# Sorting edges: GpSimd's scatters are put under a condition on the number of steps that hold edges

## The diff under test

Counting now rounds the largest number of edges up to steps of eight columns, not below one turn (`sort_steps`), and gets the number of turns from it. GpSimd reads the number of steps and issues the eight scatters of a step only where the step's number is below it; it still waits for the place of every step. The other engines do all steps of all turns, as before. The waits at the end of the sort count the scatters of each buffer by steps.

```diff
@@ count_edges, VectorE
-            own.link(dve.tensor_scalar(most[0:1, :], most[0:1, :], 1.0, float(SORT_COLS - 1), ALU.max, ALU.add))
+            own.link(dve.tensor_scalar(most[0:1, :], most[0:1, :], float(SORT_COLS - LANES + 1), float(LANES - 1),
+                                       ALU.max, ALU.add))
+            own.link(dve.tensor_copy(m["sort_steps"][0:1, :], most[0:1, :]))
+            own.link(dve.tensor_scalar(m["sort_steps"][0:1, :], m["sort_steps"][0:1, :], LANES.bit_length() - 1,
+                                       None, ALU.arith_shift_right))
+            own.link(dve.tensor_scalar(most[0:1, :], m["sort_steps"][0:1, :], float(SORT_COLS // LANES - 1), None,
+                                       ALU.add))
             own.link(dve.tensor_copy(m["sort_turns"][0:1, :], most[0:1, :]))
-            own.link(dve.tensor_scalar(m["sort_turns"][0:1, :], m["sort_turns"][0:1, :], SORT_COLS.bit_length() - 1,
-                                       None, ALU.arith_shift_right))
+            own.link(dve.tensor_scalar(m["sort_turns"][0:1, :], m["sort_turns"][0:1, :],
+                                       (SORT_COLS // LANES).bit_length() - 1, None, ALU.arith_shift_right))
@@ sort_edges, GpSimd
             used = pool.value_load(m["sort_turns"][0:1, 0:1], min_val=1, max_val=TURNS)
+            steps = pool.value_load(m["sort_steps"][0:1, 0:1], min_val=UN, max_val=STEPS)
...
                     pool.wait_ge(place_ready, i * UN + k + 1)
                     pool.nop(nofuse=True)
-                    for l in range(LANES):
-                        pool.indirect_dma_start(
...
+                    with pool.If(i * UN + k < steps):
+                        for l in range(LANES):
+                            pool.indirect_dma_start(
...
+                        pool.nop(nofuse=True)
             more_turns(pool, used, TURNS, turn)
             for q in range(SRC_BUFS):
-                pool.wait_ge(scattered[q], used * (16 * LANES * (UN // SRC_BUFS)))
+                pool.wait_ge(scattered[q], ((steps + (UN - 1 - q)) // UN) * (16 * LANES))
                 pool.nop(nofuse=True)
```

More of the change, by code:

```diff
@@ L161, in build @@
         turns_used = sb("turns_used", [P, 1], I32)
+        sort_steps = sb("sort_steps", [P, 1], I32)
         width, width_inv, width_shift, width_gap = (
@@ L840, in turn @@
                     pool.nop(nofuse=True)
-                    for l in range(LANES):
-                        pool.indirect_dma_start(
[L843 to L846, removed]
+                    with pool.If(i * UN + k < steps):
+                        for l in range(LANES):
+                            pool.indirect_dma_start(
+                                out=m["sorted_src"],
+                                out_offset=bass.IndirectOffsetOnAxis(ap=place[:, q, l:l + 1], axis=0),
+                                in_=moved[:, q, l:l + 1], in_offset=None,
+                                bounds_check=EDGES - 1, oob_is_err=False).then_inc(scattered[q], 16)
+                        pool.nop(nofuse=True)
             more_turns(pool, used, TURNS, turn)
             for q in range(SRC_BUFS):
-                pool.wait_ge(scattered[q], used * (16 * LANES * (UN // SRC_BUFS)))
+                pool.wait_ge(scattered[q], ((steps + (UN - 1 - q)) // UN) * (16 * LANES))
                 pool.nop(nofuse=True)
```

## The computation

```python
# 'edge_index': randint(ks[6], (2, N_EDGES), 0, 16 * 2048, jnp.int32), N_EDGES = 524288
M = 64 * 128                                  # 8192 nodes
src = jnp.concatenate([edge_index[0], loops])
dst = jnp.concatenate([edge_index[1], loops])
e = jax.nn.leaky_relu(a_src[src] + a_dst[dst], negative_slope=0.2)
e_max = jax.ops.segment_max(e, dst, num_segments=M)
ee = jnp.exp(e - e_max[dst])
denom = jax.ops.segment_sum(ee, dst, num_segments=M)
alpha = ee / (denom[dst] + 1e-16)
agg = jax.ops.segment_sum(h[src] * alpha[:, :, None], dst, num_segments=M)
```

## The kernel as it stood

| what | us |
|---|---|
| median of three runs (13974.77 to 13976.17) | 13975.56 |
| the profiled execution's own time | 13929.33 |
| its span in the trace | 13927.5 |
| GpSimd busy, share of the span | 10063.9 (72%) |
| VectorE busy, share of the span | 8608.6 (62%) |
| the scatters of the sort, GpSimd busy | 1113.6 |

### One profiled run, no edit

The page is one execution under the profiler, slowest core; times in us unless marked ns, Lnnn a source line. Parts: engine busy times, 40 slices in busy tenths (PEclk is TensorE's granted clock), DMA queues, the critical chain, the costliest instruction groups (busy, mean ns, idle before and its releaser), DMA issues.

```text
span 13927.5 us, 237533 instructions
## 1 busy us (share of the span) xinstructions
PE 9255.5 (66%) x66479; PEld 8202.0 (59%) x66479; DVE 8608.6 (62%) x34439; ACT 5542.5 (40%) x15103; POOL 10063.9 (72%) x10520
## 2 busy tenths in 40 slices
PE   2566520001777777777887787787777787777785
PEld 1455520001577777777776777777767777777775
DVE  9666643334666666666666666666666666666663
ACT  0233300001444544444444444444444444444442
POOL 0677777775577777777777777777777777777777
PEclk9777755555788888888888888888888888888887
DMA  5000012221233333333333333333333333333333
GB/s 213 10 7 6 6 36 23 23 23 20 74 109 111 109 110 110 109 109 111 109 110 109 110 109 109 111 109 110 109 109 109 110 109 109 109 109 109 111 108 100
DMA packets 584717, 1256.44 MB, mean 90 GB/s; under 512 B 207145, under 2 KB 309050, under 8 KB 574652
## 3 DMA queue, kind: packets, MB, share of 16 engines
q0 software_dynamic: 466976, 1089.02, 29.1%
q1 hardware_dynamic: 107132, 140.66, 2.9%
q10 hardware_dynamic: 9504, 12.98, 0.3%
HBM read 1153.16 MB, written 88.80 MB: 89 GB/s over the span
## 4 chain that ended last, share of the span: by engine, by line
POOL 25%; PE 19%; issue 14%; DVE 11%; ACT 3%; DMA 3%; DVEq 0%; POOLq 0%; ACTq 0%; PEldq 0%
POOL ring L1367 25%; PE kT_ps L1526 5%; PE v_ps L1527 5%; DMA ring<-in_memory,index 3%; DVE diag L2111 1%; PE wide L1391 1%; PE wide L1400 1%; PE wide L1383 1%; ACT diag L1730 1%; PE wide L1507 1%; PE wide L1417 1%; DVE vals_i L2037 1%; DVE rest L2036 1%; PE wide L1418 1%; PE wide L1419 1%
## 5 line engine op out<-in xcount | busy, mean ns | idle before, releaser
L1367 POOL DMA_INDIRECT ring<-in_memory,index x8192 | 7815.6, 954 | 2669.9 <-issue 2415.3
L1526 PE MATMUL kT_ps<-diag,ring 128*128 128x128 f32 x16384 | 3699.2, 313 | 692.1 <-DMA ring<-in_memory,index 682.0
L1527 PE MATMUL v_ps<-ring,diag 128*128 128x128 f32 x16384 | 3631.5, 308 | 0.0
L1526 PEld LDWEIGHTS kT_ps<-diag,ring 128*128 128x128 f32 x16384 | 2954.4, 225 | 795.9 <-issue 662.8
L1527 PEld LDWEIGHTS v_ps<-ring,diag 128*128 128x128 f32 x16384 | 2948.7, 225 | 0.0
L842 POOL DMA_INDIRECT sorted_src<-moved,place x1120 | 1113.6, 994 | 704.0 <-DVE place L754 377.8
L931 POOL DMA_INDIRECT rows<-node_table,index x1056 | 998.1, 945 | 341.4 <-issue 331.7
L1730 ACT ACTIVATE diag<-ident,mem_w 128x128 f32<-128x128 f32 x4096 | 1244.6, 386 | 0.0
L2111 DVE TENSOR_SCALAR diag<-ident,mem_w 128x128 f32<-128x128 f32 x4096 | 876.1, 303 | 199.0 <-PE v_ps L1527 157.6
L1011 PE MATMUL ends_ps<-ident,ends 128*32 128x128 f32 x3 | 0.8, 411 | 1401.3 <-DVEq L1167 1401.3
L1011 PEld LDWEIGHTS ends_ps<-ident,ends 128*32 128x32 f32 x3 | 0.3, 120 | 1401.7 <-DVEq L1167 1401.6
(11 more groups left out here) (470 smaller groups left out, 20428.7 us busy)
## 6 DMA issues: line engine op xcount, KB each, us to landing
ring<-in_memory,index POOLq DMA_INDIRECT x8192
running<-zero_row SPq DMA_DIRECT2D x48, 1024.0 KB, 26.3
routed<-in_route_wr SPq DMA_DIRECT2D x128, 257.0 KB
sorted_src<-moved,place POOLq DMA_INDIRECT x1120, 2.1
rows<-node_table,index POOLq DMA_INDIRECT x1056, 2.9
segment_first<-zero_row SPq DMA_DIRECT2D x16, 1024.0 KB, 17.9
running<-state ACTq DMA_DIRECT2D x66, 192.0 KB, 2.2
adjT<-in_adjT SPq DMA_DIRECT2D x128, 64.0 KB, 1.9
```

What stands on the lines that cost most here:

```text
L1367: pool.indirect_dma_start(out=ring[:, (h % 2) * TOP + k, :], out_offset=None, in_=io["memory"], in_offset=bass.IndirectOffsetOnAxis(ap=ind ...
L1526: pe.matmul(kT_ps[:, 0:D], row[:, 0:D], d, start=(k == 0), stop=(k == TOP - 1))
L1527: last = pe.matmul(v_ps[:, 0:D], d, row[:, D:2 * D], start=(k == 0), stop=(k == TOP - 1))
```

## Expected

GpSimd's scatter queue was taken to set the sort's end, 34.4 us behind VectorE. From 13975.6 us, less 20.4 for two steps, plus 0.7 for counting, the sum was 13956; predicted 13955 us, range 13944 to 13978.

## Measured

Change in run time: -0.24%.

| | us | executions |
|---|---|---|
| before, first chip | 13973.1 median (13965.14 to 13976.17) | 11 |
| changed, first chip | 13937.97 median (13933.01 to 13944.65) | 11 |
| before, second chip | 13932.64 median (13922.53 to 13936.74) | 33 |
| changed, second chip | 13911.35 median (13902.89 to 13940.61) | 11 |

On the first chip the ratio is 0.9976, 95% interval 0.9966 to 0.9985: 35 us less, between 21 and 48. On the second it is 0.9987 (0.9978 to 0.9996): 21 us less, between 6 and 31. The change is a gain of 0.1 to 0.2%.

What follows compares the result with a forecast made beforehand.

Steps and rivals of the forecast that it cites:

- the number of steps left out: End of the sort's scatters on GpSimd: three steps without edges at chance 0.38, two 0.33, one 0.20, none 0.09.
- so all counts: End of the sort: three steps save 30.6 us, less than GpSimd's 34.4 us lag, so the whole saving shortens the time.
- the middle case: Scatters at the sort's end: two steps left out, saving 20.4 us, for 13956 us in the sum.
- One step costs 10.2 us: GpSimd's last turn in the sort: four steps of scatters take 40.8 us, or 10.2 us a step.
- Counting costs 0.7 us: Counting, on the path: three small added VectorE instructions of about 0.2 us each, 0.7 us together.
- The conditions cost nothing, or 1 us: GpSimd's 140 sort steps: the added compare and branch cost nothing or 1 us in all, its sequencer being ahead.
- The way to the other side: GpSimd's sort steps: each branch drains the sequencer, some 0.7 us, 98 us on 140 steps, giving 14018 us; slower 0.07.
- the starting value: The whole kernel before the change: 13975.6 us, from which the forecast's sum starts.

## Looking back

### Why the prediction was half right

The main cause of the outcome is the one that was named: GpSimd is behind at the end of the sort, and the scatters without edges were at the end of its queue. Leaving out 24 of them makes the next block begin 26.0 us earlier, at 1868.56 instead of 1894.60. With the conditions kept and no scatter left out the kernel took 13947.13 us against 13932.64 of before, so nothing was gained; with the same 24 scatters left out by a written-out last turn and no condition it took 13902.72, 29.9 us less. Two steps of the forecast failed, the number of steps left out and "so all counts". Step by step:

- **The number of steps: the term that was mis-sized.** The forecast took two steps of eight scatters left out as the middle case, 20.4 us, and so 13955 us; three steps had been given the largest single chance, 0.38. The trace has 1096 scatters for 1120, so three steps are gone, 10.2 us more than the sum had. This number is a property of the edge list alone, the largest count of any partition. The durations of the scatters do not tell it: the last ones of the kernel before are as long as the others (0.97 us, each followed by 0.30).
- **One step costs 10.2 us: right.** With one step left out the next block began 10.3 us earlier than with none.
- **"So all counts": wrong.** The forecast held the 30.6 us of three steps against the 34.4 us between the last place and the end of the last scatter, and took VectorE as standing still for the 43.98 us behind its last place. Part of this gap is work of the sequencers, which is not counted as busy: behind the last place VectorE walks for 12.8 us through the empty rest of its loop over turns. In the changed kernel GpSimd's own path is slightly longer: 10.9 us of walk, from the last place on, and 3.3 of the DRAIN instruction with which it ends the block. With 3 us to close the block the end lies at 1868.56, 18.2 us behind the last place, and earlier scatters cannot move it. The last scatter came 32.3 us earlier, the next block 26.0: 6.3 us went into this second path. With the loop bounded at 36 turns on GpSimd alone the stretch behind the last place fell from 18.2 to 16.0 us, and with all engines' loops bounded so it fell to 10.5 and the scatters set the end again.
- **Counting costs 0.7 us: right.** The three added instructions took 0.53 us.
- **The conditions cost nothing, or 1 us: right in the sort, open in the whole.** With conditions and all scatters the sort ended at 1894.50 against 1894.60. GpSimd's sequencer is about 16 us ahead of its engine there. The Trainium skill, page "Advanced Engine Details and Errata", section "Engine Queue Depths", gives GpSimd a queue of 8; the traces have the MOVE with which the sequencer hands out the last scatter 16 us ahead, some 12 scatters of 1.28 us, so here the measured distance is more than the page's figure. But that kernel took 14.5 us (1.4 to 26) more than before in the timed executions, which the prediction did not have.
- **The way to the other side did not happen.** It was that each branch drains the sequencer, at 0.7 us each, which gave 14018 us; no row had shown that price. With a condition at each of 140 steps it took 1471.5 us from the first to the last scatter, without them 1474.3.

The range already reached down to three steps (13946 us by the sum), so the number of steps alone does not put the time below it. Between 13955.9 and the measured 13937.97 lie 17.9 us: 10.2 are the third step; 2.5 are the starting value, as the kernel before has a median of 13973.1 over eleven executions and had 13975.56 over three; the second path takes 3.9 back, since three steps less the added counting were to bring 29.9 us and brought 26.0; and 9.1 are left. By these 9.1 the times of the first chip (35.1 us apart) differ by more than the traces do. They are not explained; the interval of that difference, 21 to 48 us, holds 26.0, and on the second chip the same change was worth 21 us. So on which side of the range's edge the time fell was in part chance.

### What to carry to other kernels

An idle gap of an engine is not slack until it is known what its sequencer does in it: a loop with a fixed bound and a condition goes on after the last useful turn, and here this took 11 to 13 us that no busy time shows. Work that is cut from the tail of the slowest engine gains only down to the next path's end, with its loop's remainder counted. The branches of the sequencer stand in the trace under the lines of the loop; looking there before the forecast would have shown this path in the kernel before. Where the gain depends on how much of the data is empty, that number has to be taken from the data: 8 to 24 scatters of 1.28 us decide here between nothing that can be measured and 0.2%.

### What the hardware showed that was not expected

**Walking an empty loop is slow.** In the changed kernel the 13 empty turns and 5 empty groups are 38 compare-and-branch instructions and as many register operations on each engine. They took 12.8 us on VectorE, 10.9 on GpSimd and 8.4 on ScalarE, 0.5 to 0.7 us a round. The same is to be seen in counting, in the kernel before, where VectorE's loop has the same shape and bound; its first instruction behind the loop, in the timeline:

```profile
377.52 0.69 DVE L401 COPY lane_count<-counts_ps 128x512 f32<-128x512 f32 x1 [13.14 <-issue]
```

13.14 us in which it waited for nothing that the profile shows, and the branches of the loop fill them up to 377.3. The Trainium skill, page "Advanced Engine Details and Errata", section "Control Flow Timing", gives about 108 ns for a compare-and-branch; an estimate from that page, for 38 of them, is 4.1 us, and the measured walks are two to three times that. The record of such a branch is only 0.06 us long on VectorE (50/62/69 ns), and most of a round lies between the records; what fills it is not shown. The same skill's page "Runtime: NRT & Kernel Launch", section "Instruction fetch mechanics", says that a taken branch out of the instructions already fetched has to wait for a fetch; each empty round jumps over the body of a turn, but no run here shows a fetch.

**GpSimd's indirect DMAs have two lengths, by the execution.** From the first to the last gather of the later layers the traces have these times (first and last start of the line of the gathers):

| kernel | scatter, median ns | gather, median ns | first to last gather, us | profiled execution, us | median of all, us |
|---|---|---|---|---|---|
| before | 972 | 946 | 10312.1 | 13929.33 | 13973.1 |
| last turn written out | 972 | 946 | 10309.1 | 13900.44 | 13902.72 |
| conditions, all steps | 972 | 946 | 10320.4 | 13938.66 | 13947.13 |
| shorter loops, all engines | 972 | 946 | 10318.8 | 13907.45 | 13903.68 |
| changed, first chip | 974 | 949 | 10342.6 | 13935.85 | 13937.97 |
| changed, second chip | 974 | 949 | 10344.6 | 13940.61 | 13911.35 |
| one step left out | 974 | 949 | 10347.7 | 13957.83 | 13934.7 |
| shorter loop, GpSimd | 974 | 949 | 10344.6 | 13939.01 | 13905.47 |

The first row's timed median is that of the first chip; its profiled execution, at 13929.33, lies outside the eleven timed there (13965.14 to 13976.17) and inside those of the second chip. The rows for one of each, the last turn written out and the changed kernel on the second chip:

```profile
L1374 POOL DMA_INDIRECT ring<-in_memory,index x8192: 942/946/1459, 3569.3 to 13878.4; - x200
```

```profile
L1377 POOL DMA_INDIRECT ring<-in_memory,index x8192: 943/949/1452, 3574.2 to 13918.8; - x200
```

3 ns on 8192 gathers are 25 us, the size of the whole effect. It need not be the kernel's: with the shorter loop of GpSimd the profiled execution took 13939.01 us and the ten others 13898.59 to 13909.95, though only the profiled one has a trace to read the gathers from. Thus one profile against another says nothing of a 25 us difference here; the place of the next block does.

**Open.** Within the group of 972 ns the two kernels with conditions take 10320.4 and 10318.8 us from first to last gather, the two without 10312.1 and 10309.1. This is 7 to 11 us in code that the change does not touch, and near the size of the 14.5 us by which the kernel with conditions and all scatters was slower. Four single profiles on more than one chip do not settle it, and nothing was run to tell whether the place of the later code plays a part. The 9 us of the first chip that the sort does not hold, and the 10 by which the kernel with all scatters lies further from the changed kernel in time than in the trace, are open in the same way.
